# Gated attention block with a routed expert layer: 25 of 36 weight units are split in the second phase instead of the first

## The diff under test

- Units 0 to 10 are still split in the first phase, in its steps -3 to 7. The other 25 are loaded, scaled and split in the second phase, one at each of the steps -6 to 18, on ACT (high half, one instruction) and DVE (low half), out of a ring of 8 buffers. PE waits for all of them before the first routed tile.
- Units are stored per expert (two up, two down), so the shared expert needs units 0 to 3.
- SP issues 8 of these loads at the start of the second phase, then the 16 zero row writes, and then goes into its steps, in which the other 17 loads stand. The store of 1.8 MB of spare rows goes from the start of the second phase to step 2 of the first.
- SP's waits for the row numbers and for the zero rows stand at the first routed load; the stores of the 12 finished tiles are spread over the shared positions.
- In the first phase POOL's waits for the routing result stand before `QR` instead of before the `WFL` subtract.

```diff
 GP, TK = D, D + 1
-UP, DOWN = 0, 2 * (E + 1)
+UP, DOWN = 0, 2
+N1 = 11
+NW = NU - N1
 ND = 12
...
         gains = sb("gains", [P, 2])
+        spare_in = sem("spare_in")
         seen = sb("seen", [P, 2, NL], F16)
...
                 if s is None:
-                    return tile_of(LN1) + -after
+                    return None
                 s -= after
-                return Idx(s - FIRST) if 0 <= s - FIRST < NU else None
+                return Idx(s - FIRST) if 0 <= s - FIRST < N1 else None
...
+                def spare_rows():
+
+                    sp.dma_start(by_expert[NL * CAP:NL * CAP + SPARE * P, :], pad_d[NL * P:PADS * P, :]
+                                 ).then_inc(spare_in, 16)
+
                 def step(tile_of, s):
...
                                      ).then_inc(ctx_in[t.slot(2)], 16)
-                steps(sp, step, {FIRST + 1: constants, FIRST + 2: rotations})
+                steps(sp, step, {FIRST + 1: constants, FIRST + 2: rotations, 2: spare_rows})
...
                         pool.wait_ge(w_hi, u.at(1, 1))
-                        c = tile_of(SCAT)
-                        if c is not None:
-                            pool.wait_ge(pos_done, c.at(1, 1))
-                            pool.wait_ge(xn2_done, c.at(1, 1))
                         nc.gpsimd.tensor_tensor(WFL[:, bass.ds(u.at(1), 1), :].rearrange("p o n -> p (o n)"),
...
                         wait(pool, qt, t.at(1, -1))
+                        c = tile_of(SCAT)
+                        if c is not None:
+                            pool.wait_ge(pos_done, c.at(1, 1))
+                            pool.wait_ge(xn2_done, c.at(1, 1))
                         nc.gpsimd.tensor_tensor(QR[:, t.slot(2), :], QKC[:, 0:D], swp[:, 0:D], ALU.add)
...
                     if t is not None:
-                        if u is None:
+                        if tile_of(PROJ) is None:
                             pool.wait_ge(pos_done, t.at(1, 1))
...
                         pe.wait_ge(rots if d % 2 == 0 else g_done, T)
-                        pe.wait_ge(w_lo, DOWN + 2)
+                        pe.wait_ge(w_lo, 4)
                         pe.wait_ge(x2_lo, d + 1)
...
         NP = E0 + NJ
-        RX, RY, RH = 16, 4, 4
+        RX, RY, RH, RS = 16, 4, 4, 8
         with ExitStack() as c2:
...
             yb = s2("yb", [P, RY, D])
+            stage2 = s2("stage2", [P, RS, F])
             nt, cum, delta, junk2 = (s2(n, [P, 2, E + 1]) for n in ("nt", "cum", "delta", "junk2"))
...
             written = sem("written")
+            w2_in = [sem(f"w2_in{k}") for k in range(RS)]
+            w2_hi, w2_lo = sem("w2_hi"), sem("w2_lo")
             added = [sem(f"added{k}") for k in range(RY)]
...
             LOAD, XTR, UPS, SPLIT, DNS = 5, 2, 1, 0, -2
+            WLOAD, WPREP = 13, 6
             LOOPS = ((E0 + 5, E0 + 69),)
-            STEPS = (-5, NP + 2)
+            STEPS = (-6, NP + 2)
...
+            def expert_unit(at, offset):
+
+                v, _ = at(offset)
+                return v if v is not None and v.c < NW else None
+
             def landed(n, k):
...
             def _(sp):
+                def load_unit(v):
+
+                    wait(sp, w2_lo, v.at(1, 1 - RS))
+                    sp.dma_start(stage2[:, v.slot(RS), :], wf_d[bass.ds(v.at(1, N1), 1)].rearrange("o p n -> p (o n)")
+                                 ).then_inc(w2_in[v.slot(RS)], 16)
+                for v in range(RS):
+                    load_unit(Idx(v))
                 sp.wait_ge(zrows_known, 1)
-                sp.dma_start(by_expert[NL * CAP:NL * CAP + SPARE * P, :], pad_d[NL * P:PADS * P, :]).then_inc(zfill, 16)
                 regs = [sp.alloc_register(f"zeros{e}") for e in range(E)]
...
                         sp.dma_start(by_expert[bass.ds(r, P), :], pad_d[b:b + P, :]).then_inc(zfill, 16)
-                sp.wait_ge(rows_known, 1)
-                sp.wait_ge(zfill, (NL + 1) * 16)
...
                                  X[:, bass.ds(t.at(1), 1), :].rearrange("p o d -> p (o d)")).then_inc(written, 16)
-                for t in range(ND):
-                    put(Idx(t))
-
                 def step(at):
...
                         wait(sp, added[j.slot(RY)], j.per(RY, 16, 16 * (1 - RX // RY)))
+                        if j.c == 0:
+                            sp.wait_ge(rows_known, 1)
+                            sp.wait_ge(spare_in, 16)
+                            sp.wait_ge(zfill, NL * 16)
                         r = sp.value_load(ints[0:1, bass.ds(j.at(1), 1)], min_val=0, max_val=NL * CAP + SPARE * P - P)
                         sp.dma_start(xg[:, j.slot(RX), :], by_expert[bass.ds(r, P), :]).then_inc(xg_in[j.slot(RX)], 16)
+                    v = expert_unit(at, WLOAD)
+                    if v is not None and v.c >= RS:
+                        load_unit(v)
+                    p, kind = at(UPS)
+                    if kind == "shared" and p.c < ND:
+                        put(p)
                     p, kind = at(DNS)
...
                                              scale=share[:, j.slot(RH):j.slot(RH) + 1]).then_inc(y_out, 1)
+                    v = expert_unit(at, WPREP)
+                    if v is not None:
+                        act.wait_ge(w2_in[v.slot(RS)], v.per(RS, 16, 16))
+                        nc.scalar.activation(WFH[:, bass.ds(v.at(1, N1), 1), :].rearrange("p o n -> p (o n)"),
+                                             stage2[:, v.slot(RS), :], ACT.Copy, scale=WS).then_inc(w2_hi, 1)
                 steps2(act, step)
...
                                           ).then_inc(share_done, 1)
+                    v = expert_unit(at, WPREP)
+                    if v is not None:
+                        dve.wait_ge(w2_hi, v.at(1, 1))
+                        vec.scalar_tensor_tensor(out=row(WFL, v + N1), in0=stage2[:, v.slot(RS), :], scalar=WS,
+                                                 in1=row(WFH, v + N1), op0=ALU.mult, op1=ALU.subtract
+                                                 ).then_inc(w2_lo, 1)
                 steps2(dve, step)
...
                             known[c + k, j.i is None] = pe.snap(regs[k], min_val=0, max_val=E - 1)
-                    return known[key] * 2 + 2
+                    return known[key] * 4 + 4
...
                             j = routed(p)
+                            if j.c == 0 and j.i is None:
+                                pe.wait_ge(w2_lo, NW)
                             pe.wait_ge(xg_lo, j.at(1, 1))
...
     downs = np.concatenate([np.asarray(L0_ffn_W2).reshape(2, 2, P, D), np.asarray(L0_ffn_Wd).reshape(2 * E, 2, P, D)])
-    wf = np.concatenate([ups, downs.transpose(0, 2, 1, 3).reshape(2 * E + 2, P, F)])
+    downs = downs.transpose(0, 2, 1, 3).reshape(2 * E + 2, P, F)
+    wf = np.concatenate([np.concatenate([ups[2 * e:2 * e + 2], downs[2 * e:2 * e + 2]]) for e in range(E + 1)])
     c32, c16 = tables()
```

## The program it belongs to

```python
# x, ctx: (16, 256, 256) float32; 4096 tokens in rows of 256
x = x + tanh(g_xattn[0]) * retention(layernorm(x), ctx, ctx)   # 16 heads, decay mask, gated output
xt = layernorm(x).reshape(4096, 256)
probs = softmax(xt @ Wg)                       # 8 experts
topv, topi = top_k(probs, 2)
topv = topv / sum(topv)
moe = sum over the 2 chosen e of topv[e] * (gelu(xt @ Wu[e]) @ Wd[e])    # Wu 256x512, Wd 512x256
shared = gelu(xt @ W1) @ W2                    # for every token
x = x + tanh(g_ffn[0]) * (shared + moe)
```

## Where the time went without the edit

| | before |
|---|---|
| median of 3 runs | 723.55 us (723.5 to 723.71) |
| the profiled execution's own time | 724.19 us |
| its span | 722.0 us |
| mean granted TensorE clock, share of full speed | 0.978 |
| first phase: from the start to PE's last matmul of it | 0 to 408.2 us |
| second phase: first instruction behind the barrier | 414.4 us |
| 20 shared tiles on PE, start to start | 418.3 to 470.2 us |
| busy in 200 to 300 us (the loop of the first phase) | PE 96.4, DVE 88.2, ACT 55.7, POOL 94.1 us |
| the same in 440 to 450 us (shared tiles) | PE 10.0, DVE 4.3, ACT 4.3, POOL 0 us |
| landing of a 129 KB read of sorted rows, median | 2.4 us |
| landing of a 129 KB zero row write, median | 3.8 us |
| `WFL` subtract on POOL in the first phase | 36 times, 1.16 us each |
| `stage` and `WFH` on ACT in the first phase | 0.63 us each |

### Its profile

How to read it: one execution, slowest core, us unless ns; L and a number is a source line. 1 busy time by engine, 2 the same in 40 slices (tenths; PEclk the granted TensorE clock), 3 DMA queues, 4 the chain that set the end, 5 groups by cost and what they waited for, 6 DMA issues and landing times. The chain is left out here.

```text
span 722.0 us, 22104 instructions
## 1 busy us (share of the span) xinstructions
PE 662.2 (92%) x6969; PEld 533.1 (74%) x6970; DVE 445.7 (62%) x1556; ACT 402.7 (56%) x995; POOL 457.7 (63%) x392
## 2 busy tenths in 40 slices
PE   1788999999999999999899589999999999999994
PEld 1677878888787788887578579977777777777772
DVE  5556788888888888888667433444444444444441
ACT  4444565565455556455455244466666776666662
POOL 3468689999999999999885200015555555555554
PEclk9999999999999999999689889999999999999998
DMA  7121112212212221211101074249988889877774
GB/s 251 59 61 59 54 52 90 80 54 87 87 47 84 87 65 66 87 59 39 59 32 46 31 236 140 74 106 135 133 130 131 130 131 129 132 130 130 130 116 61
DMA packets 88461, 68.78 MB, mean 95 GB/s; under 512 B 48562, under 2 KB 80946, under 8 KB 87860
## 3 DMA queue, kind: packets, MB, share of 16 engines
q1 hardware_dynamic: 74100, 49.36, 26.6%
q0 software_dynamic: 14304, 18.69, 17.1%
HBM read 34.91 MB, written 26.83 MB: 86 GB/s over the span
## 5 line engine op out<-in xcount | busy, mean ns | idle before, releaser
L1168 POOL DMA_INDIRECT out<-yb,xg x78 | 121.7, 1560 | 187.8 <-ACT yb L1216 183.5
L1412 PE MATMUL yD<-WFH,hs 128*128 (+1 forms) x784 | 144.4, 273 | 2.4 <-issue 2.4
L406 POOL TENSOR_TENSOR pout<-pin,pexp 128x2 f32<-128x2 f32 x78 | 124.1, 1602 | 21.3 <-DVE pin L724 20.8
L1412 PE MATMUL yD<-WFL,hs 128*128 (+1 forms) x392 | 106.8, 273 | 0.0
L1380 PE MATMUL uA<-WFH,xgs 128*128 x312 | 105.5, 379 | 0.0
L1412 PEld LDWEIGHTS yD<-WFH,hs 128*128 128x128 f16 x784 | 76.7, 98 | 11.0 <-issue 3.2
L455 POOL DMA_INDIRECT rows_by_expert<-xn,posi x64 | 65.6, 1025 | 22.4 <-issue 14.9
L523 ACT ACTIVATE rT<-bR 128x256 f32<-128x256 f32 x32 | 12.3, 384 | 121.1 <-PE bR L969 94.2
L643 DVE TENSOR_TENSOR sim<-bS,c 128x512 f32<-128x512 f32 x96 | 63.3, 687 | 23.4 <-PE bR L969 14.6
L1278 DVE TENSOR_TENSOR hk<-g,hk 128x256 f16<-128x256 f32 x78 | 33.2, 425 | 67.0 <-ACT hk L1183 67.0
L1290 DVE TENSOR_TENSOR hs<-hT,hs 128x256 f16<-128x256 f32 x78 | 33.1, 425 | 66.4 <-ACT hs L1204 65.5
(11 more groups left out here) (181 smaller groups left out, 1749.7 us busy)
## 6 DMA issues: line engine op xcount, KB each, us to landing
xg<-rows_by_expert SPq DMA_DIRECT2D x78, 129.0 KB, 2.4
stage<-wf_in SPq DMA_DIRECT2D x36, 256.0 KB
X<-x_in SPq DMA_DIRECT2D x32, 128.0 KB, 2.9
ctxb<-ctx_in SPq DMA_DIRECT2D x32, 128.0 KB
out<-X SPq DMA_DIRECT2D x32, 128.0 KB, 1.8
rows_by_expert<-pad_in SPq DMA_DIRECT2D x16, 129.0 KB, 3.8
rows_by_expert<-pad_in SPq DMA_DIRECT2D x1, 1806.0 KB, 8.3
hs<-hk SPq DMA_TRANSPOSE x78, 3.5
```

Of the source, the lines that this page charges most:

```text
L406: nc.gpsimd.tensor_tensor(pout[:, m.slot(2), a:b], pin[:, m.slot(2), a:b], pexp[:, a:b], ALU.pow).then_inc(done, 1)
L1168: pool.indirect_dma_start(out_d[:, :], bass.IndirectOffsetOnAxis(ap=xg[:, j % RX, TK:TK + 1].bitcast(I32), axis=0), yb[:, j % RY, :], None ...
L1412: z = mm(yD[p.slot(2)][:, :], st, mo, start=k == 0 and q_ == 0, stop=k == FC - 1 and q_ == 2)
```

## Forecast, written ahead of the run

The prediction took POOL to set the first phase's pace or stand close to it, with DVE and PE the near next limit. From 723.5 us it took 12 us off and added 8 us for the second phase: 719.5 us, range 711 to 727.

## Measured

The edit cost 0.84% of the run time.

| | before | after |
|---|---|---|
| median | 723.63 us (4 runs, 723.5 to 723.76) | 729.74 us (4 runs, 727.98 to 731.53) |
| ratio to before, 95% interval | | 1.0084 [1.0059, 1.011] |
| span of the profiled execution | 722.0 us | 729.7 us |
| first phase, start to the first instruction behind the barrier | 414.39 us | 410.99 us (-3.40) |
| from there to the first routed matmul of weights | 55.68 us | 66.86 us (+11.18) |

The kernel became slower: in the traces the first phase gave 3.4 us, and the shared tiles of the second phase took 11.2 us more. The changed kernel was timed once more in a later batch: 728.88 us against 724.0 us, ratio 1.0062 [1.0045, 1.0079].

A forecast was written before the change was run, and what follows sets the result against it.

The forecast's parts named there:

- POOL sets the pace or stands close to it: First phase's loop: POOL's steps follow each other in 10.6 us without idle, 1.16 us of each a weight unit's subtract.
- the next limit 0.5 us a step away: First phase's loop: DVE is 88% busy, PE has short waits, so 25 steps gain 0.5 us each, 12 us in all.
- Small DVE instructions wait for POOL's running one: First phase's loop: a 128x1 DVE subtract takes 0.40 us, a 128x16 one 0.78 us, seemingly waiting for POOL's instruction to end.
- The loss at the start of the second phase: Unit 8, issued behind 16 zero row writes, lands at about 434 us; PE goes on at about 437, losing 7 us.
- perhaps 1 us: Start of the second phase: a further loss from ACT's first five units and a lower clock after the stall.
- The split itself fits beside PE: Second phase: 0.63 us of ACT and some 0.7 us of DVE fit in a shared step of 2.65 us, both 43% busy.
- The strongest way to the other side: DVE and PE hold the first phase's step: gain only 5 us, second phase loses 8 us, 727 us; slower overall given 0.24.

## Review

### Why the prediction was wrong

The forecast was 719.5 us, faster; measured were 729.74 us, 0.84% slower [1.0059, 1.011]. The main cause is the order of SP's DMA issues at the start of the second phase: the ninth weight unit is issued behind 16 zero row writes that hold SP for 12.2 us, ACT stands in front of it with the next tile's split in its own program order, PE stands still for 5.35 us and then runs at the lower clock. With the zero row writes put between the loads, and nothing else changed, the shared stage (from the barrier to the first routed matmul) took 58.3 us instead of 66.9 us, against 55.7 us before, and the kernel 720.6 us (ratio to before 0.9962 [0.9933, 0.9992]). A loss of 8 us there had been foreseen, and it was 11.2 us; what failed is the gain of 12 us set against it, of which 3.4 us came.

- **"POOL sets the pace or stands close to it", and the next limit 0.5 us a step away (12 us in all): this step failed.** POOL did go over 200 us without a wait for another engine, and it did hold the loop, but only by about 0.1 us a step over what the other engines set. The loop's first 28 steps took 294.07 us before and 291.70 us after. With 2.7 us of other work taken from POOL in each step of the kernel before, and all weight subtracts left in, it was 291.58 us; with the same taken from the changed kernel, a pair of steps stayed at 20.99 us. In the two traces the whole first phase gave 3.40 us (first instruction behind the barrier at 410.99 and not 414.39 us). The trace of the kernel before had the sign: up to the 11th tile POOL fell behind the others (from 10.5 to 15.3 us between ACT's `rT` and POOL's `y` of the same tile), and in those steps pairs already took 20.9 to 21.1 us, the same as at those tiles after the change.
- **Small DVE instructions wait for POOL's running one: right, and worth little.** A 128x1 subtract shrank from mostly 0.4 to 0.5 us to 0.14 to 0.20 us; the 0.78 us of a 128x16 instruction, from which the forecast also read it, stood in one step of four, with 0.16 us in the others. DVE's busy time in 200 to 300 us fell from 88.2 to 82.6 us. DVE then waited up to 1.05 us for PE at the rank addition. In the kernel before with 2.7 us of POOL's power taken out instead, such a subtract was still held (0.58 us), and yet 28 steps took 291.6 us, no more than after the change. The Trainium skill, page "SBUF — State Buffer", section "SBUF: two separate sides", says that DVE and GpSimd share a port pair as an exclusive lock, for two-port modes of DVE, or two SBUF inputs of DVE against a GpSimd instruction that reads SBUF, and that whoever starts first keeps it for its whole instruction. The trace of the kernel before agrees: a subtract of 0.40 us on DVE ended at 257.48 us, the weight subtract on POOL at 257.46 us.
- **The next limit was not PE alone.** With four matmuls (0.44 us) less in each step of the changed kernel the short steps stayed at 9.78 us and the long ones fell by about 0.3 us. PE hands each tile to DVE and ACT and takes it back (`xcs`, `rT`), and its weight loads waited 19.2 us for them over 200 us, where it was 15.0 us. Which of the two engines limits the loop beside PE stays open, for no run shortened them.
- **The loss at the start of the second phase, 7 us plus perhaps 1 us: mechanism right, size too small.** The ninth unit was forecast to land at 434 us and PE to go on near 437 us; it landed at 432.76 us and PE went on at 434.80 us, but everything began 3.4 us earlier. Measured from the barrier, the sixth shared tile began 8.3 us later than before, and the lower clock behind the gap cost 1.6 us more (24 matmuls 2.74 us, not 1.34 us), the wait for the last unit 1.1 us. In all it was 11.2 us. The part of the loss called "perhaps 1 us" was 2.8 us: ACT took the first units ahead of the first tile, PE waited 1.97 us, not 0.75 us, for the third tile, and the tiles behind that gap ran at the lower clock too.
- **The split itself fits beside PE: right.** With the 25 units neither loaded nor split the shared stage was 55.7 us, with the zero rows between the loads 58.3 us, so 25 units of work on ACT and DVE and 6.4 MB of loads cost 2.5 us: 1.3 us at the first tiles and 1.1 us before the first routed one.
- **The strongest way to the other side, 727 us, came nearest**: a gain of 5 us in the first phase and a loss of 8 us in the second, where 3.4 and 11.2 us came. It was given too small a chance, since the 0.5 us a step had no row behind it.

One rule points the other way here. The Trainium skill, page "Perfetto Trace Analysis", section "Identifying the Most-Contended Engine", says to optimize the engine with the highest occupancy first and to judge PE by other measures than its busy share. In this case's loop POOL had 94%, more than DVE's 88%, and giving it room brought 2.4 us in 28 steps.

### What to carry to other kernels

An engine without idle time in a loop need not be what the loop costs: look for a stretch in which it still runs behind the others without holding them, and take the step of that stretch as what can be reached. Where work is moved under a stage that has room, room on the engines isn't enough; check who issues its loads, what stands ahead of them in that queue's program order, and what stands behind the waiting instruction on the engine that consumes them. Seven steps between a load's place in the program and its use did not protect the ninth unit here, since its load stood behind 16 other issues on the same engine; a deeper ring was not tried.

### What the runs showed of the hardware

Near 345 to 365 us PE's granted clock fell to its lower level (1.2 of 2.4 GHz) in six of the eight traces taken and stayed at 1.00 in two. In the three shown here PE was busy 9.3 to 9.6 of 10 us from 330 to 340 us. The granted clock is the last number but two of a row (1.00 is full speed, 0.50 the lower level), for the kernel before, the kernel after and the kernel with the zero rows between the loads:

```profile
350.00:355.00 5.00, 4.53 (x44) 3.53 (x45) 3.01 (x15) 0.89 (x2) 4.53 (x5) 0.50 0.15 50
355.00:360.00 5.00, 4.96 (x50) 3.61 (x42) 2.20 (x9) 1.84 (x5) 4.65 (x4) 0.50 0.15 55
```

```profile
350.00:355.00 5.00, 5.00 (x54) 3.66 (x54) 1.91 (x6) 0.39 (x1) 4.22 (x3) 0.50 0.05 16
355.00:360.00 5.00, 3.88 (x30) 2.94 (x29) 2.38 (x11) 3.31 (x6) 2.32 (x2) 0.50 0.01 3
```

```profile
350.00:355.00 5.00, 4.15 (x70) 3.10 (x69) 3.59 (x18) 0.77 (x2) 4.34 (x4) 1.00 0.15 53
355.00:360.00 5.00, 3.79 (x61) 3.30 (x59) 3.49 (x17) 3.19 (x6) 4.39 (x5) 1.00 0.01 3
```

Three steps there took 10.74 + 11.01 + 11.33 = 33.1 us before and 10.01 + 8.54 + 8.41 = 27.0 us in the third kernel. That is 6 us, as much as the whole measured effect, and executions of one kernel lie up to 9 us apart (717.92 to 727.06 us). A shorter stretch of this kind lies between 30 and 40 us: the first copy `rT` began at 40.4 to 40.8 us in three traces and at 43.1 to 43.9 us in the other five. The granted clock over 35 to 40 us was 0.88 to 1.00 in the three and 0.55 to 0.75 in the five. So a time from the start of the span to a later point carries up to 3 us of the one and 6 us of the other, and the 3.40 us of the first phase is less certain than the 2.4 us of its 28 steps at full clock. What starts the stretches stays open; no run here was made for them. The causes above rest on the lengths of stages in the traces, and not on the totals of single executions.

SP's own issues took time that does not follow their size. The 16 zero row writes of 129 KB (DRAM to DRAM, at a row read from a register) held SP for 12.18 us, 0.76 us each: 0.52 us for nearly every issue itself, the rest mostly register work. The first 8 weight loads of 256 KB took 4.95 us, with a median of 0.43 us and one of 1.42 us; a load issued after 440 us or a 129 KB read of sorted rows took 0.34 or 0.35 us. The Trainium skill, page "DMA: Bandwidth & Descriptors", section "Issuing engines are not separate DMA queues", calls the sequencer's time to start a DMA usually small relative to the DMA itself. For a single write the trace agrees (0.76 us, and 2.9 us to its landing), but 16 in a row were 12 us in which SP could issue nothing else.
